# A residual addition of a gated recurrent layer: VectorE's additions and GpSimd's accumulating transfers

## What was changed

In tiles 0 to 14 VectorE no longer adds x. Instead GpSimd waits until all four parts of `y` are transposed and issues four transfers that read x from HBM and add it to `y` in SBUF, each with 32 partitions of 16 runs of 512 bytes. SyncE's store of these tiles waits for those four transfers, and not for VectorE's addition. The last tile is left as it was. Since `x_q` of tile 0 is no longer read, its load is dropped. Everything else in SyncE's order stays.

```diff
         def _(sp):
...
             load_quad(1, 1)
-            load_quad(0, 0)
...
-            def store(t):
-                sp.wait_ge(y_ready, K * t + K)
+            def store(t, last=False):
+                if last:
+                    sp.wait_ge(y_ready, K)
+                else:
+                    sp.wait_ge(x_added, 16 * NQ * (t + 1))
                 for q in range(NQ):
                     sp.dma_start(out_quad[q, :, bass.ts(t, G), :],
                                  y[q * Q:(q + 1) * Q, :, :]).then_inc(y_stored, 16)
...
             store(NT - 2)
-            store(NT - 1)
+            store(NT - 1, last=True)
...
         def _(pool):
...
+            def add_x(t):
+
+                pool.wait_ge(y_turned, K * t + K)
+                for q in range(NQ):
+                    pool.dma_start(y[q * Q:(q + 1) * Q, :, :], x_quad[q, :, bass.ts(t, G), :],
+                                   accum_op=ALU.add).then_inc(x_added, 16)
+
+            add_x(0)
             with pool.Fori(2, NT) as t:
                 inverse_std(t)
+                add_x(t - 1)
...
             def ln_apply(t, parity, groups):
 
-                dve.wait_ge(xq_loaded[parity], 8 * NQ * (t - parity) + 16 * NQ)
+                dve.wait_ge(xq_loaded[parity], 8 * NQ * (t - parity) + 16 * NQ * parity)
...
                 def plus_x(m):
-                    if first and m == 0:
-                        dve.wait_ge(xq_loaded[0], 16 * NQ)
+                    if not last:
+                        return
                     dve.wait_ge(y_turned, K * t + m + 1)
                     dve.tensor_tensor(y[:, :, m::K], y[:, :, m::K], x_q[:, parity, :, m::K], ALU.add).then_inc(y_ready, 1)
```

More of the change, by code:

```diff
@@ L153, in minlstm_gated_moe_kernel @@
             sem(n) for n in ("sum_ready", "y_turned", "y_ready", "y_stored"))
+        x_added = sem("x_added")
         bound_step, dist_summed, flag_ready = sem("bound_step"), sem("dist_summed"), sem("flag_ready")
```

## What the kernel has to compute

```python
xn = layernorm(x)
z  = sigmoid(xn @ W_z + b_z)                 # fast and slow half, 256 columns each
h  = scan(h[t] = (1 - z[t]) * h[t-1] + z[t] * (xn @ W_h + b_h)[t])   # along the tokens
attn = sigmoid(h @ W_g + b_g) * h
ffn  = square(relu(xn @ Ws1)) @ Ws2  +  routed experts
out  = x + attn + ffn                        # the residual x is what the change is about
```

## The kernel as it stood

| What | us |
|---|---|
| median of three runs | 754.91 |
| the profiled execution: its own time, its span | 755.72, 753.8 |
| TensorE, VectorE, ScalarE, GpSimd busy | 730.8, 630.6, 297.8, 39.7 |
| TensorE busy from 75 to 350, 350 to 446, 446 to 700 us | 275.00, 96.00, 254.00 |
| stores of two successive tiles begin at | 389.23 and 434.03 |
| additions of x, L520, 64 of 1085 ns | 67.2 |

### One profiled run, no edit

One profiled execution on the slowest core, in us unless ns is written; L12 is line 12 of the kernel. 1 busy time (PEld: TensorE's weight loads), 2 busy tenths in 40 slices (PEclk: granted clock), 3 DMA queues, 4 the chain that ended last, 5 costly groups with the idle time before them and its releaser, 6 DMA issues.

```text
span 753.8 us, 9968 instructions
## 1 busy us (share of the span) xinstructions
PE 730.8 (97%) x3136; PEld 586.0 (78%) x3136; DVE 630.6 (84%) x1053; ACT 297.8 (40%) x632; POOL 39.7 (5%) x37
## 2 busy tenths in 40 slices
PE   6989999999999999999999999999999999999993
PEld 5868888888888888888888888888888888888872
DVE  5699798997979889798897979899797998979745
ACT  5652444325343342534425244432535334253230
POOL 6330000000000000000000000000000000000000
PEclk9999999999999999999999999999999999999997
DMA  8800605114060320606024060511506032040202
GB/s 306 197 0 1 168 0 119 51 34 133 0 167 0 94 73 10 157 0 163 4 60 107 0 167 0 117 50 29 138 0 167 0 87 80 7 105 0 57 0 57
DMA packets 79454, 54.73 MB, mean 73 GB/s; under 512 B 3152, under 2 KB 70736, under 8 KB 79312
## 3 DMA queue, kind: packets, MB, share of 16 engines
q1 hardware_dynamic: 79280, 54.55, 27.9%
q0 software_dynamic: 160, 0.01, 0.0%
HBM read 37.77 MB, written 16.78 MB: 72 GB/s over the span
## 4 chain that ended last, share of the span: by engine, by line
PE 94%; DVE 3%; DMA 1%; ACT 1%; issue 0%; SPq 0%; DVEq 0%
PE pj L637 94%; DMA wz_in<-in_L_attn_W_zf_dram 1%; ACT wz_hi L319 1%; DVE xn L416 1%; DVE y L514 0%; DVE y L520 0%; DVE mean_rstd_all L406 0%; DVE wz_lo L556 0%; DVE gate L508 0%; DVE h L484 0%; SPq L230 0%; DVE gate L503 0%; ACT gate L373 0%; DVE h_lo L460 0%; DVE zh L471 0%
## 5 line engine op out<-in xcount | busy, mean ns | idle before, releaser
L347 ACT ACTIVATE z<-pj,bias 128x512 f32<-128x512 f32 x64 | 44.2, 691 | 171.1 <-PE pj L637 170.7
L471 DVE SCALAR_TENSOR_TENSOR zh<-pj,bias,z 128x512 f32<-128x512 f32 x64 | 47.8, 747 | 70.3 <-PE pj L637 58.3
L637 PE MATMUL pj<-xT_hi,wz_hi 128*128 128x512 f32 x256 | 102.0, 398 | 4.3 <-DVE xT_lo L428 4.3
L637 PE MATMUL pj<-h_hi,wg_hi 128*128 128x512 f32 x256 | 101.9, 398 | 3.4 <-DVE h_lo L460 3.4
L637 PE MATMUL pj<-xT_hi,wz_lo 128*128 128x512 f32 x256 | 101.8, 398 | 0.0
L637 PE MATMUL pj<-xT_lo,wz_hi 128*128 128x512 f32 x256 | 101.8, 398 | 0.0
L637 PE MATMUL pj<-h_hi,wg_lo 128*128 128x512 f32 x256 | 101.4, 396 | 0.0
L637 PE MATMUL pj<-h_lo,wg_hi 128*128 128x512 f32 x256 | 101.4, 396 | 0.0
L637 PE MATMUL pj<-xT_hi,wh_hi 128*128 128x512 f32 x256 | 101.0, 394 | 0.0
L637 PE MATMUL pj<-xT_lo,wh_hi 128*128 128x512 f32 x256 | 100.9, 394 | 0.0
L637 PE MATMUL pj<-xT_hi,wh_lo 128*128 128x512 f32 x256 | 100.9, 394 | 0.0
(11 more groups left out here) (81 smaller groups left out, 1216.6 us busy)
## 6 DMA issues: line engine op xcount, KB each, us to landing
x_q<-in_L_attn_x_dram SPq DMA_DIRECT2D x64, 256.0 KB, 4.9
out_dram<-y SPq DMA_DIRECT2D x64, 256.0 KB, 4.4
x_tok<-in_L_attn_x_dram SPq DMA_DIRECT2D x15, 1024.0 KB, 7.5
x_tok<-in_L_attn_x_dram SPq DMA_DIRECT2D x4, 256.0 KB, 3.7
gate<-in_L_attn_W_g_dram SPq DMA_DIRECT2D x1, 1024.0 KB, 9.8
wz_in<-in_L_attn_W_zf_dram SPq DMA_DIRECT2D x1, 512.0 KB, 6.3
wz_in<-in_L_attn_W_zs_dram SPq DMA_DIRECT2D x1, 512.0 KB, 7.1
y<-in_L_attn_W_hf_dram SPq DMA_DIRECT2D x1, 512.0 KB, 8.0
```

What stands on the lines that cost most here:

```text
L347: act.activation(z[:, c % 2, :], u[:, :], ACT.Sigmoid, bias=bias[:, c:c + 1]).then_inc(z_a_ready, 1)
L471: dve.scalar_tensor_tensor(zh[:, c % 2, :], pj_bank(Z_H + 2 * c + 1)[:, :], bias[:, K + c:K + c + 1], z[:, c % 2, :], ALU.add, ALU.mult).t ...
L637: mm = pe.matmul(dst, st, mv, start=(i == 0 and j == 0), stop=end)
```

## Expected

TensorE was taken to bound the kernel at 44.8 us a tile; the removed additions gave nothing, and the loop of 37.9 us plus D near 10.5 added 3.6 us a period, 50 us in 14 tiles: 805 us, range 765 to 860.

## Timing with the edit

Run time went up by 11.5%.

The changed kernel takes 841.28 us (median of four runs, 839.79 to 846.35) against 755.32 us of the kernel before: a ratio of 1.1147, 95% interval 1.1098 to 1.1197, or 86.0 us more. The profiled execution took 840.57 us, with a span of 838.8 us.

A forecast was written before the change was run, and what follows sets the result against it.

The forecast's parts named there:

- the removed additions: On VectorE: 60 additions of 1.08 us, 65 us in all, give nothing since TensorE waits for none of them.
- a loop over one tile of 37.9 us plus D: From SyncE's store through x_q load, normalization and TensorE to the next store; the change is hidden up to D = 6.9 us.
- The 37.9: Store and loads 12.0 us, normalization to h_lo 8.6, TensorE's 63 matmuls 14.7, last sum and transpose about 2.6.
- The estimate of D: Last transpose of y to landing of GpSimd's four transfers: about 1 us per issue, 6 to 7 to land, near 10.5.
- The 50 us: Cost of D in the tile loop: a period stretched by 3.6 us, in 14 tiles.
- The sum, 805 us: Whole changed kernel: predicted slower at 805 us, range 765 to 860, with chance 0.85 of slower.
- The strongest way to the other side: GpSimd's added transfers issue and land like small ones, D near 7 us, time 755 us; same had chance 0.12.

## Review

### Why the prediction was right, and what it left out

**The main cause.** In SyncE's one queue, the load of x for the normalization of tile t+2 stands behind the store of tile t, and with the change the store began 10.2 us behind the last transpose of `y` instead of 1.3, for the four issues and the landing. The load came so late that VectorE stood 5.5 to 8.2 us for it in each of 14 tiles (89.9 us in all) and TensorE 58.8 us for the `h_lo` that VectorE makes behind it. With nothing moved but that load, to ahead of the store and behind a wait for the last reader of its buffer, and all accumulating transfers left in, the kernel took 756.37 us instead of 841.28, against 755.32 before.

**That the removed additions are worth nothing: right.** VectorE's busy time fell from 630.6 to 575.5 us, 10 less than the 65 that the prediction counted from 60 full lengths. In the kernel with the load moved ahead, VectorE has the same relief (575.0 us) and the time is 1.0022 times that before.

**That slower follows from a loop over one tile of 37.9 us plus D: right, at three values of D.** The loop runs from the start of a store over the x load, the normalization, `h_lo` and TensorE's products to the next tile's last transpose of y; D runs from there to the start of the next store. Accumulating transfers from GpSimd have D of 10.2 us, and stores 47.8 and 48.1 us apart where the clock stayed up. Plain ones from GpSimd, which write x over y instead of adding it, have 8.6 us, for which the loop gives 46.5, and the 11 periods at full clock without a late issue measure 46.0 to 47.2, 46.7 in the mean. Plain loads on SyncE's queue, which write x over y too, have 7.4 to 7.8 us and stores 45.6 us apart in the mean, and that kernel took 765.73 us though nothing of GpSimd's transfers or of the addition was left in it. The 37.9 was better than its terms: in one tile of the kernel after, store and loads took 12.1 us, the normalization up to `h_lo` 7.9 and the rest 17.7, for 12.0, 8.6 and 17.3, so the misses partly cancelled; in single tiles at full clock the loop without D measured 37.3 to 38.8 us over the kernels in which the store waited for the added transfers and the load stood behind it.

**The estimate of D, 1 us for each issue and 6 to 7 us to land, 10.5 together: near.** It was 1.1, 5.8 and 10.2 us, with the landing just under what was said. The 50 us that the prediction took from it were 14 times 3.3, 46 us. The Trainium skill (DMA: Bandwidth & Descriptors, SWDGE vs HWDGE vs iDMA) says that accumulation in flight is to be had on GpSimd's path alone. By that, the shorter D of SyncE's queue was never open to this change; no run here shows that restriction.

**The sum, 805 us: 36 us too low, since two terms were left out.** The range up to 860 us held the 841.28, but its middle rested on latency alone and no term stood for its upper half: that it held was width, and not insight. The first missing term is the clock. A stretched tile makes TensorE stand still for about 3 us, and in 11 of the 14 periods the granted clock then fell to 0.50 (1.2 GHz) for some microseconds, so that the period was near 51 us and not 48. With 20 small transposes put into each of those waits the clock held at 1.00 in all calm tiles but the one behind the worst late issue, and the kernel took 817.70 us, 23.6 less. The second is that GpSimd issued four of its transfers 3.3 to 4.6 us late, though nothing in the program held them, in 3 of the 15 tiles. In that kernel with the waits filled, the three tiles' stores were 51.7, 53.5 and 50.9 us apart instead of 48.1, about 12 us in all. Over the 14 periods between the first 15 stores, the kernel after took 86.1 us more than the one before and 26.9 more than the one with the waits filled. So latency gave 46 us, late issues about 12, the clock about 27, and about 1 is left; the filled kernel lost 3.3 us at its start and end, and that is why its time fell by 23.6 only. Both terms were out of sight in the loop, where TensorE never waited and GpSimd issued nothing. But the first had a sign in the kernel's start:

```profile
11.04 1.25 PE L643 MATMUL tp<-ident 128*128 128x128 f32 x10
16.61 0.77 PE L637 MATMUL pj<-xT_hi,wz_hi 128*128 128x512 f32 x1 [4.31 <-DVE xT_lo L428]
17.17 0.63 PE L637 MATMUL pj<-xT_hi,wz_lo 128*128 128x512 f32 x1
17.60 0.63 PE L637 MATMUL pj<-xT_lo,wz_hi 128*128 128x512 f32 x1
```

There TensorE does ten transposes in 1.25 us, stands still for 4.31 us, and then begins its matmuls 0.43 us apart instead of 0.233.

**The strongest way to the other side, that GpSimd's transfers are no dearer than its small ones and D stays at 7: wrong in both terms.** Even without the addition, with x written over y, four issues of GpSimd take 2.63 us and the landing 4.8, D is 8.6, and the kernel took 788.85 us. The addition brought the issue of four to 4.40 us and the landing to 5.8, and with them the time from 788.85 to 841.28 us.

### What to carry to other kernels

Before work is moved from an engine to a transfer, follow the queue that will wait for it: whatever stands behind that wait in order moves too, and what counts is the slack of the tightest of those, here 1.5 us of the x load, and not the slack of the store, which had some 25 (it had landed near 397, and the next tile wrote `y` at 422.65). Price it as a loop over one tile, and see whether the late item can be issued ahead of the wait; here one moved load was worth 85 us. The change itself had made that move possible: the additions had been the last reader of `x_q`, up to the moment the store could begin, and without them the buffer was free as soon as the tile was normalized. So after taking a reader away, look again at what may now be issued earlier. Where the sum makes TensorE stand still for microseconds, add a term for its clock: here 27 us over 11 stretched periods, about 2.4 us for each.

### What the runs showed of the hardware

- The clock did not fall after each wait of the same size: it stayed at 1.00 after waits of 2.87, 3.02 and 3.16 us and fell to 0.50 after others of 2.69, 2.79 and 2.92 us. What told them apart stays open. Twenty transposes (2.35 us) in front of the wait, which left 1.02 us of it in one tile, kept it at 1.00.
- An accumulating transfer of 256 KB in runs of 512 bytes took 1.1 us to issue on GpSimd and a plain one 0.66; the queue moved the same 15.74 MB in 31840 packets against 4960.
- In 60 accumulating transfers GpSimd issued four 3.0 to 5.2 us late (3.3 to 4.6 in the kernel after), in about every fifteenth position and in the same positions in each kernel that had them; in 60 plain ones it was one, the 32nd. That points to something used up by packets or descriptors, but it was only argued from the counts: no run changed it.
